# Scan bodies in straight code, expert work only where a piece is still to come, and a shorter opening

### Which function is being tuned?

```python
# expert layer, per token
logits = tokens @ router_w.T + router_b
gates = softmax over the two largest logits, zero for the other two
for ei in range(4):
    hid = gelu(tokens @ fc1_w[ei].T + fc1_b[ei])
    out = out + gates[..., ei:ei + 1] * (hid @ fc2_w[ei].T + fc2_b[ei])
x = x + scale[0] * out

# scan layer, forward and on the reversed sequence, weights shared
x_norm = layernorm(x) * gamma + beta
xr, z = split(x_norm @ W_in)                   # 192 channels each
xr = silu(causal_conv4(xr) + conv_b)
dt = softplus((xr @ W_xproj)[:6] @ W_dt + b_dt); B, C = the other 2 x 16
h = exp(dt * A) * h + (dt * xr) * B            # 192 channels x 16 states
y = (sum over states of h * C + xr * D) * silu(z) @ W_out
out = (forward + reversed) * 0.5 + x
```

### Which lines change?

Every pair of bodies is written out by a Python loop, with constants for the waits, in place of loops that run on the engines. A pair knows its piece: `pc = 6 + pair`. Where `pc` is past the last of the 64 pieces, the pair has no expert layer for it (in the last six pairs), and it has no second half of a piece where that isn't there (in the last five). The opening makes six pieces of the first image; the u projections, the first dt and the second stand at pieces 3, 4 and 5 in place of 4, 5 and 7. So pieces are made six ahead of the pair in place of eight. The first dt's product goes ahead of the gates of images 1 to 7 on VectorE. A window load waits for exactly the pieces that it reads, and the reversed windows leave three columns out. The zero padding of the first image in DRAM has its own semaphore, so that the first windows don't wait for the padding of the other images. Two semaphores that only counted waits are gone.

```diff
@@ -98,13 +98,18 @@
 D_BANKS = [("D1", 1), ("D0", 2)]
 
 
-def bank_uses(odd, next_rev, fin):
+def bank_uses(odd, next_rev, fin, first, second):
+
     out = [("OUT", 1)] if fin else []
     z = [("Z1", 2), ("Z0", 1)] if next_rev else []
     if odd:
-        return (D_BANKS + [("H3", 0)] + out + [("H4", 2), ("H5", 1), ("G3", 2), ("G4", 0), ("U0", 1), ("G5", 2), ("U1", 0)] + z)
-    return (D_BANKS + [("Y2", 0), ("MU", 0)] + out + [("GT", 2), ("VAR", 0), ("H0", 1), ("H1", 2), ("H2", 0),
-                                                       ("G0", 2), ("G1", 0), ("U0", 1), ("G2", 2), ("U1", 0)] + z)
+        uses = [("H3", 0)] + out + [("H4", 2), ("H5", 1), ("G3", 2), ("G4", 0), ("U0", 1), ("G5", 2), ("U1", 0)] + z
+    else:
+        uses = [("Y2", 0), ("MU", 0)] + out + [("GT", 2), ("VAR", 0), ("H0", 1), ("H1", 2), ("H2", 0),
+                                               ("G0", 2), ("G1", 0), ("U0", 1), ("G2", 2), ("U1", 0)] + z
+    absent = ((not first) * ("GT", "H0", "H1", "H2", "H3", "H4", "H5", "G0", "G1", "G2", "G3", "G4", "G5")
+              + (not second) * ("Y2", "MU", "VAR"))
+    return D_BANKS + [use for use in uses if use[0] not in absent]
 
 
 def count(uses, bank):
@@ -125,6 +130,10 @@
 
 PB = 8
 
+FIRST = 6
+PIECES = IMGS * NCH
+LAST = FIRST - 1
+
 
 def piece_fills(j):
 
@@ -141,24 +150,26 @@
 
 
 
-ROUTED = ((1,), (2, 3), (4, 5), (6, 7), (), (), (), ())
+ROUTED = ((1,), (2, 3), (4, 5), (6, 7)) + ((),) * (FIRST - 4)
+
+AT_U, AT_D0, AT_D1 = LAST - 2, LAST - 1, LAST
 
 
 def prologue_fills():
 
     out = router_fills(0)
-    for j in range(NCH):
+    for j in range(FIRST):
         first, gates = piece_fills(j)
         out += first
         if j == 1:
             out += [("setup", "SB", 1), ("setup", "SD", 2), ("setup", "SA", 1)]
         for i in ROUTED[j]:
             out += router_fills(i)
-        if j == 4:
+        if j == AT_U:
             out += [(f"u{c}", f"U{k}", 1 + k) for c in range(2) for k in range(2)]
-        if j == 5:
+        if j == AT_D0:
             out += [("d0", name, bank) for name, bank in D_BANKS]
-        if j == 7:
+        if j == AT_D1:
             out += [("d1", name, bank) for name, bank in D_BANKS]
         out += gates
     return out
@@ -186,63 +197,26 @@
 PRO = [PROLOGUE.fills[i] - count(D_BANKS, i) for i in range(WB)]
 
 
-def kinds():
-
-    half = NCH // 2
-    return [(0, 0, 1, False, 1), (0, 1, half - 2, False, 0), (0, half - 1, 1, True, 0),
-            (1, 0, 1, False, 0), (1, 1, half - 2, False, 1), (1, half - 1, 1, True, 1)]
-
-
-def pair_uses(run):
-    rev, _, _, last, before = run
-
-    return (bank_uses(False, rev == 1, before == 1), bank_uses(True, (rev == 1) != last, rev == 1))
-
-
-def fills(run, i):
-
-    even, odd = pair_uses(run)
-    return run[2] * (count(even, i) + count(odd, i))
-
-
-PER_IMAGE = [sum(fills(run, i) for run in kinds()) for i in range(WB)]
-
-
-def bodies(eng, body):
-
-
-    def go(img, run, start):
-        rev, p0, pairs, last, before = run
-        even, odd = pair_uses(run)
-        per = [count(even, i) + count(odd, i) for i in range(WB)]
-
-        def pair(q):
-
-            base = [start[i] + (q - p0) * per[i] for i in range(WB)]
-            first = Uses(even, base)
-            base = [base[i] + count(even, i) for i in range(WB)]
-            second = Uses(odd, base)
-            base = [base[i] + count(odd, i) for i in range(WB)]
-            body(img, q, rev, 0, p0 == 0, last, before, p0, first, first, second)
-            body(img, q, rev, 1, False, last, rev, p0, second, first, Uses(D_BANKS, base))
-
-        if pairs > 1:
-            with eng.Fori(p0, p0 + pairs) as q:
-                pair(q)
-        else:
-            pair(p0)
-        return [start[i] + fills(run, i) for i in range(WB)]
-
-    opening, rest = kinds()[0], kinds()[1:]
-    start = go(0, (*opening[:4], None), PRO)
-    with eng.Fori(0, IMGS - 1) as img:
-        at = [start[i] + img * PER_IMAGE[i] for i in range(WB)]
-        for run in rest:
-            at = go(img, run, at)
-        go(img + 1, opening, at)
-    at = [start[i] + (IMGS - 1) * PER_IMAGE[i] for i in range(WB)]
-    for run in rest:
-        at = go(IMGS - 1, run, at)
+def bodies(body):
+
+    half, at = NCH // 2, PRO
+    for pair in range(PIECES):
+        img, rev, q = pair // NCH, pair % NCH // half, pair % half
+        last = q == half - 1
+
+        before = None if pair == 0 else (pair - 1) % NCH // half
+        after = (pair + 1) % NCH // half
+        pc = FIRST + pair
+        uses = [bank_uses(odd, (after if odd else rev) == 1, (rev if odd else before) == 1, pc < PIECES, pc <= PIECES)
+                for odd in range(2)]
+        made = []
+        for use in (*uses, D_BANKS):
+            made.append(Uses(use, at))
+            if use is not D_BANKS:
+                at = [at[i] + count(use, i) for i in range(WB)]
+        even, second, following = made
+        body(img, q, rev, 0, last, before, pc, even, even, second)
+        body(img, q, rev, 1, last, rev, pc, second, even, following)
 
 
 def chunk_of(q, rev, odd):
...
-            def load_window(image, chunk, par, pieces):
-                if pieces is not None:
-                    wait_alone(s_xns, pieces * 16 + 16)
-                sp.dma_start(win[:, par, :], xn_d[bass.ds(image, 1), :, bass.ds(chunk * CH, WIN)].rearrange("o c t -> (o c) t")).then_inc(s_win[par], 16)
+            def load_window(image, chunk, par, rev):
+
+                pieces = min(image * NCH + min(chunk + 1 + rev, NCH), PIECES)
+                sp.wait_ge(s_xns, pieces * 16 + 16)
+                skip, width = (TAPS - 1) * rev, CH + TAPS - 1
+                sp.dma_start(win[:, par, skip:skip + width], xn_d[image, :, chunk * CH + skip:chunk * CH + skip + width]).then_inc(s_win[par], 16)
...
+                if j == AT_U - 2:
+                    for c in range(2):
+                        sp.wait_ge(s_pad[0], 16 * (2 + PIX // 1024))
+                        load_window(0, c, c, 0)
...
-                if j == 5:
+                if j == AT_D0:
+                    for k in (1, 0):
+                        make_dt(k, by["d0"], 0)
                     gates(2, 1, IMGS)
                     dve.sem_inc(s_ready, 1)
-                    for k in (1, 0):
-                        make_dt(k, by["d0"], 0)
...
-                    if i in GATED[odd]:
+                    if first and i in GATED[odd]:
                         gate_hidden((3 if odd else 0) + GATED[odd].index(i), u)
...
-                if not odd:
+                if second:
                     normalise(pc - 1)
```

More of the change, by code:

```diff
@@ L428, in body_number, with piece @@
             return img * BODIES + q * 2 + (NCH * rev + odd)
[L430 to L435, removed]
+        def piece(pc):
+            return pc // NCH, pc % NCH
         def finished(img, q, rev, odd):
@@ L568, in pad @@
                 for start in (0, PADW - (TAPS - 1)):
-                    sp.dma_start(xn_d[bass.ds(i, 1), :, start:start + TAPS - 1].rearrange("o c t -> (o c) t"), zero).then_inc(s_pad, 16)
+                    sp.dma_start(xn_d[bass.ds(i, 1), :, start:start + TAPS - 1].rearrange("o c t -> (o c) t"), zero).then_inc(s_pad[i > 0], 16)
                 for k in range(PIX // 1024):
                     sp.dma_start(xn_d[bass.ds(i, 1), C:C + 1, TAPS - 1 + 1024 * k:TAPS - 1 + 1024 * (k + 1)].rearrange("o c t -> (o c) t"),
-                                 one).then_inc(s_pad, 16)
-            load_piece(0, NCH - 1)
+                                 one).then_inc(s_pad[i > 0], 16)
+            load_piece(0, LAST)
             sp.wait_ge(s_zero, 1)
@@ L578, in _ @@
             pad(1)
-            for j in range(NCH - 1):
+            for j in range(LAST):
                 store_x2(0, j, j, PROLOGUE.by[f"p{j}"])
-                if j == 5:
+                if j == AT_D0:
                     store_bc(0, 0)
@@ L588, in _ @@
                     load_high(0, 0)
-                for i in ROUTED[j + 2] if j + 2 < NCH else ():
+                for i in ROUTED[j + 2] if j + 2 < FIRST else ():
                     if i > 3:
@@ L616, in store_y, with body @@
                 sp.dma_start(y_d[bass.ds(chunk, 1), low, :, :].rearrange("o p t -> (o p) t"), yf[:, low, :]).then_inc(s_ys[low], 16)
             def load_y(low, stored, chunk, after):
-                wait_alone(s_ys[low], stored * 16 + 16)
-                wait_alone(s_sum, after)
+                sp.wait_ge(s_ys[low], stored * 16 + 16)
+                sp.wait_ge(s_sum, after)
                 sp.dma_start(yb[:, low, :], y_d[bass.ds(chunk, 1), low, :, :].rearrange("o p t -> (o p) t")).then_inc(s_yl[low], 16)
-            def body(img, q, rev, odd, head, last, before, p0, u, even, ahead):
+            def body(img, q, rev, odd, last, before, pc, u, even, ahead):
@@ L624, in body @@
                 fin = before == 1
-                n, pc = body_number(img, q, rev, odd), piece_number(img, q, rev)
-                par, nxt, j = odd, 1 - odd, q + (NCH // 2) * rev
```

(130 more changed lines are left out.)

64 lines of the change are left out of this document (26 added, 38 removed).

### Where does the old version spend its time?

How to read it: one execution, slowest core, us unless ns; L and a number is a source line. 1 busy time by engine, 2 the same in 40 slices (tenths; PEclk the granted TensorE clock), 3 DMA queues, 4 the chain that set the end, 5 groups by cost and what they waited for, 6 DMA issues and landing times.

```text
span 5761.7 us, 66910 instructions
## 1 busy us (share of the span) xinstructions
PE 4606.5 (80%) x13259; PEld 1361.9 (24%) x13259; DVE 5275.6 (92%) x4497; ACT 4525.8 (79%) x6861; POOL 5156.4 (89%) x2128
## 2 busy tenths in 40 slices
PE   8877887778877788777887788777887778877787
PEld 3222222222222222222222222222222222222222
DVE  2599999999999999999999999999999999999998
ACT  3678887887878887887887887878787888888886
POOL 0399999999999999999999999999999999999998
PEclk8977887878887788888887788877887788888888
DMA  4467777677777677677677677677677677777776
GB/s 110 101 165 175 171 168 174 165 172 171 172 165 174 160 176 175 160 176 171 166 174 170 162 173 175 164 172 167 167 176 169 162 175 173 171 174 166 172 177 155
DMA packets 419915, 959.61 MB, mean 167 GB/s; under 512 B 56944, under 2 KB 57193, under 8 KB 384984
## 3 DMA queue, kind: packets, MB, share of 16 engines
q1 hardware_dynamic: 419544, 955.73, 70.1%
HBM read 771.41 MB, written 184.11 MB: 166 GB/s over the span
## 4 chain that ended last, share of the span: by engine, by line
issue 21%; PE 20%; DMA 17%; DVE 17%; ACT 11%; POOL 9%; SPq 3%; DVEq 1%; ACTq 1%; POOLq 0%
DVE X L1396 10%; PE ps L785 6%; POOL X L1502 6%; DMA bc_d<-bc 5%; DVE X L1380 4%; PE ps L764 4%; DMA lo_d<-bc 3%; DMA lo<-lo_d 3%; PE ps L819 3%; ACT ps L1115 2%; POOL X L1492 2%; DMA xf<-x_d 2%; DMA out<-xf 2%; DMA hi_d<-S 2%; ACT L1000 1%
## 5 line engine op out<-in xcount | busy, mean ns | idle before, releaser
L1502 POOL TENSOR_TENSOR X<-X,cR 128x2048 f32<-128x2048 f32 x768 | 3478.5, 4529 | 62.0 <-POOL carry L1500 0.2
L1396 DVE TENSOR_TENSOR_SCAN X<-ps,carry,X 128x512 f32<-128x512 f32 x2688 | 3262.6, 1261 | 162.8 <-ACT ps L1115 138.8
L1115 ACT ACTIVATE ps<-hi,amat 128x512 f32<-128x512 f32 x2048 | 1376.5, 682 | 635.7 <-DVE X L1396 632.0
L819 PE MATMUL ps<-X,red 128*32 128x512 f32 x6144 | 898.9, 663 | 420.2 <-POOL X L1502 419.3
L1492 POOL TENSOR_TENSOR X<-lo,bR 128x2048 f32<-128x2048 f32 x258 | 1168.1, 4528 | 71.9 <-DMA lo<-lo_d 71.2
L1380 DVE TENSOR_TENSOR X<-hi,ps 128x2048 f32<-128x2048 f32 x512 | 1159.0, 2264 | 37.9 <-PE ps L819 36.9
L785 PE MATMUL ps<-win,w_u 97*128 97x512 f32 (+1 forms) x2080 | 1159.3, 709 | 1.4 <-DMA win<-xn_d 0.9
L1115 ACT ACTIVATE ps<-lo,amat 128x512 f32<-128x512 f32 x1026 | 687.1, 677 | 139.5 <-DVE X L1396 97.1
L800 PE MATMUL ps<-xr,wd 128*96 128x512 f32 (+1 forms) x520 | 443.7, 951 | 282.6 <-ACT xr L1070 233.3
L785 PEld LDWEIGHTS ps<-win,w_u 97*128 97x128 f32 (+1 forms) x2080 | 388.7, 198 | 675.9 <-issue 656.6
L764 PE MATMUL ps<-hid,w 128*96 128x512 f32 x852 | 445.9, 659 | 69.2 <-ACT ps L1044 64.9
(11 more groups left out here) (125 smaller groups left out, 4102.1 us busy)
## 6 DMA issues: line engine op xcount, KB each, us to landing
hi<-hi_d SPq DMA_DIRECT2D x516, 512.0 KB, 8.4
bR<-bc_d SPq DMA_DIRECT2D x516, 256.0 KB, 4.5
cR<-bc_d SPq DMA_DIRECT2D x516, 256.0 KB, 7.2
lo<-lo_d SPq DMA_DIRECT2D x516, 256.0 KB, 4.7
hi_d<-S SPq DMA_DIRECT2D x258, 256.0 KB, 8.1
y_d<-yf SPq DMA_DIRECT2D x128, 256.0 KB, 9.5
yb<-y_d SPq DMA_DIRECT2D x112, 256.0 KB, 9.6
win<-xn_d SPq DMA_DIRECT2D x130, 196.3 KB
```

Source lines behind the costliest of these rows:

```text
L819: last = mm(p_y[GRP * j:GRP * j + GRP, :], red[:, :], X[:, slot(par, s), j, :], start=False, stop=(s in (LOW - 1, NB - 1)), skip_group_che ...
L1115: A_(p_a[i % RING][:, :], dt, ACT.Exp, scale=amat[:, column(i):column(i) + 1]).then_inc(s_exp, 1)
L1396: V.tensor_tensor_scan(h, a, h, 0.0 if head else carry[:, i:i + 1], ALU.mult, ALU.add).then_inc(s_scan, 1)
L1502: G.tensor_tensor(batch(par, s), batch(par, s), quads(cR, par, s), ALU.mult).then_inc(s_hc, 1)
```

### How long did it take before?

| | |
|---|---|
| measured time | 5758.67 us |
| profiled execution: its time / its span | 5763.48 us / 5761.7 us |
| busy in the span: VectorE / GpSimd / TensorE / ScalarE | 5275.6 / 5156.4 / 4606.5 / 4525.8 us |
| 1006 to 1692 us (one image): VectorE / GpSimd / TensorE busy | 650.33 / 639.58 / 542.85 us |
| granted TensorE clock, share of full speed, whole run | 0.827 |
| instructions | 66910 |

### What was predicted before the run?

VectorE and GpSimd were taken to set the pace together in the scan bodies. Opening 30, loops 35, register work 10 and unused work 18 us sum to 93 us off 5758.7 us: 5666 us, range 5625 to 5712 us.

### Did it help?

Run time went down by 1.2%.

The changed kernel took 5692.2 us (median of 4 runs, 5687.55 to 5696.57) against 5761.19 us before: a ratio of 0.9878 (interval 0.9862 to 0.9893), 69 us less. 5666 us had been predicted.

The account below looks back on a forecast made before the run.

Parts of the forecast that it names:

- 35 us for the loops and 10 us for the register work of waits: Loops written out: 35 us from ScalarE and VectorE waits on "issue" once per image, 10 us more from waits' register work.
- The opening gives 30 us: Opening: two pieces leave it, 36 us of TensorE; 30 us counted, as the first chunk's operand stores and loads remain.
- SyncE may wait about 3 us once per image, with slack behind it: Chunk 7's window needs a piece stored one body earlier; a store lands in some 11 us; SyncE may wait about 3 us.
- 18 us for the unused work, 3 us a pair: Last pairs: unread pieces go wholly in six; GpSimd then binds, about 3 us a pair won, 18 us in all.
- The strongest rival: Window's wait holds up SyncE's loads each image, fetches stop straight code 2 us every pair: 5839 us; slower given 0.03.

### Why was the prediction right, and where its sum was too large?

**The main cause.** Most of the gain comes with the straight code, and the part whose cause is shown is the jump back of the loop over the images. Before, all engines jumped back six times at an image's end. Each time ScalarE stopped 3.9 to 7.8 us, instruction packets followed the jump (14 in 20 us; the short jump of an inner loop brought none and no stop), and VectorE idled 32.7 us in all. Keeping the loops but never taking that jump gave 29 us (20 to 39) of the 69 us, and the body that holds it fell from 44.6 to 40.7 us. Writing out all loops and nothing else gave 26 us (17 to 35), no more than that. With everything of the change but the shorter opening and the left-out expert work, the gain was 49 us (39 to 59). The 20 us or so between these go by the whole times to the small companions of the straight code (narrower windows, waits for exactly the pieces read, waits that are no longer counted, the other order of the first dt and the gates); which of them, and where in an image, stays open, since the traces don't show it beyond their scatter. Whether halved register work has a part in the 29 us stays open too; with no register work left the gain was not larger.

The Trainium skill (Runtime: NRT & Kernel Launch, Instruction fetch mechanics) says that a taken branch to a target outside the pages at hand "forces a DMA fetch of the target page before execution can continue", while straight code is fetched ahead, mostly hidden. The traces agree on both: a stop of 4.1 us with the packets behind it at the far jump, no stop at the jump of a short loop, and none in the straight code.

**"35 us for the loops and 10 us for the register work of waits."** Right in kind, and in size partly by luck. The 45 us look like the 42.7 us in the trace between the images and the 49 us of the kernel without the other two parts. But writing out the loops, which takes away every jump and all 18829 register instructions, gave 26 us (17 to 35) alone. The rest came with the companions, which the sum doesn't name, and nothing shows 10 us for registers. The place was off by a body: the jump stands behind the second body of an image, not at its start.

**"The opening gives 30 us."** Too large, and the more so as it is partly paid back. The two dropped pieces freed VectorE 32.9 us earlier, but the first scan came only 22.5 us earlier, since it now waits 10.3 us for GpSimd's product of operands that SyncE sends behind the fifth piece's residual store. One piece less stands ahead of that store (it went out at 192.3 us, 207.3 us before), which is 15 us; most of the other 7.5 us is the wait for the last pieces, which was the limit before (the scan began at 240.6 us, GpSimd's product had been there from about 234.0 us). That the dt itself isn't the limit was shown by moving 8 us of gate arithmetic in front of it again: the first scan began no later (215.0 us, against 213.0 and 218.1 us in two traces with the dt first).

**"SyncE may wait about 3 us once per image, with slack behind it."** The wait is there, about 3 us, but there was no slack. Six pieces ahead, the window of chunk 7 waits for a store of the body before; the sixth body took 41.8 us (41.7, 42.6 and 42.8 in three other traces) against 40.6 us, some 1.1 to 2.2 us an image, 9 to 17 us in the run. GpSimd feels it: in the sixth bodies of the eight images its waits for the load of its next operands are 10 to 21 us together in the four kernels with pieces six ahead, and 0.3 to 3.5 us in the five with pieces eight ahead. With the opening put back to eight pieces and all else kept, the sixth body took 40.7 us and the ratio was 0.9878, the same as that of the whole change. Its first scan was 26 us later; this and its last image, which is 6.5 us shorter as eight pairs in place of six have no expert work, made up for it. The six in place of eight pieces were worth nothing that could be measured.

**"18 us for the unused work, 3 us a pair."** About half: putting it back cost 8 us in the stretch of the last image and 11 us in the whole time, 1.3 to 1.9 us a pair. The prediction let GpSimd bind, which loses 1.3 us a pair, and still counted 3 of VectorE's 4.0 us as won. In the whole last image VectorE's busy time fell by some 23 us and GpSimd's by some 7 us, and the time by 8.9 us: close to what GpSimd was spared, though no run separates the two engines. TensorE's granted clock in that stretch fell from 0.85 to 0.76 as its load became lighter, and VectorE's wait for the state sums there rose from 11.1 to 22.2 us; that this took part of the gain is possible and not shown, since the kernel that brought the clock back to 0.87 by repeating projections also held up the projections and lost 66 us in the last image.

**The strongest rival**, stops of 2 us for fetches in every pair of straight code and thus 5839 us, didn't come: in no straight kernel does ScalarE or VectorE wait on "issue" for more than 0.2 us, and the instructions fetched fell from 3.89 to 3.03 MB. The forecast of faster held, and the range of 5625 to 5712 us held the time. The sum of 93 us was 24 us too large. In the two traces, which differ by 74 us, its terms of 30, 45 and 18 us came out as 22.5, 42.7 and 8.9 us; the middle one is what is left after the window's wait, counted as free, took some 10 us back. The other 5 us are the difference between the traced executions and the medians.

### What carries over to other kernels?

Look in the list of waits for "issue" that comes as often as an outer loop turns, and for instruction packets right behind it: that jump can be written out, while a loop whose second trip fetches nothing may stay. Work that is dropped from the start gives no more than the next limit allows, so ask what the first main instruction waits for once the old limit is gone; here it was a chain of stores and loads in one DMA queue. And a buffer made fewer pieces ahead turns a free load into a wait in every round: price that against what is saved once.

### What did the hardware show that was not expected?

A DMA queue's order hid arithmetic ahead of a store: a store whose data were ready at 193.0 us went out at 198.28 us, behind an earlier store's landing and eight loads. With 8 us of VectorE work put ahead of it, it went out only 2.1 us later, counted from the store ahead of it in the queue, and the scan that hangs on it began no later. A branch of the loop over the images that falls through costs nothing that can be seen, while the same branch taken stopped ScalarE 3.9 to 7.8 us, with instruction packets behind it. With 12% less busy time on TensorE (241.9 against 274.2 us of 338) its mean granted clock fell from 0.85 to 0.76, and with repeated projections it rose to 0.87. And 12 matmuls more a body, about 7.7 us, ahead of the next chunk's projections lengthened each of the last twelve bodies by 5.5 us (65.7 us in the last image), although TensorE is busy only 79% of the whole span. The 7.7 us are an estimate, from 12 matmuls of 645 ns, their mean in that image.
